# A decoder block for 2048 tokens: self attention's projections moved to four PSUM banks of their own in a new order, with idle transposes at the start

## The diff under test

- `kv0` to `kv3` and `q0` to `q3` accumulate in the four banks of `quad`, in an order and under two semaphores of their own (`proj_rdy`, `proj_out`). The two `acc` banks hold only transposes in these stretches. The instructions of stage 1 are put in a new order on TensorE, ScalarE, VectorE and GpSimd; TensorE also waits for the pieces of the weights one by one.
- The context buffer has four tiles in place of two. `fold_experts`, eight matmuls on weights alone, stands among the projections.
- TensorE transposes the identity 24 times before the first tile and 6 times after it, into a bank that is overwritten later.
- The first two tiles of x come by a DMA each. SyncE no longer begins by adding the starting values to the semaphores; GpSimd does it, after it made the identity.
- In the FFN, pieces 6 and 7 of the weights change places, the first `down` waits for its last piece in the middle, `norm(5)` stands ahead of `up03`, and ScalarE splits the next half's first weight pieces between the parts of the FFN's last quarter. GpSimd spreads its additions of beta.

```diff
-FIRST = ("*ln0 *ln1 *kv0 *ln2 *ln3 *kv1 *ln4 *ln5 *kv2 *ln6 *ln7 *kv3 "
-         "*q0 *ctx0 *ctx1 *q1 *ctx2 *ctx3 *q2 *ctx4 *ctx5 *q3 *ctx6 *ctx7 " + SELF_END)
-BETWEEN = (FFN + " *ln0 *ln1 latt3 up30 up31 up32 up33 *ln2 *ln3 *ln4 *ln5 *kv0 *kv1 *kv2 *q0 *q1 *ln6 *ln7 *kv3 "
-           "*ctx0 *ctx1 *q2 *ctx2 *ctx3 *ctx4 *q3 *ctx5 *ctx6 *ctx7 " + SELF_END)
+FIRST = ("*ln0 *ln1 *ln2 *ln3 *ln4 *ln5 *ctx0 *ctx1 *ln6 *ln7 "
+         "*ctx2 *ctx3 *ctx4 *ctx5 *ctx6 *ctx7 " + SELF_END)
+BETWEEN = (FFN + " *ln0 *ln1 latt3 up30 up31 up32 up33 *ln2 *ln3 *ln4 *ln5 *ctx0 *ctx1 *ctx2 *ctx3 *ln6 *ln7 "
+           "*ctx4 *ctx5 *ctx6 *ctx7 " + SELF_END)
...
+PROJ = [{name: n for n, name in enumerate(names.split())}
+        for names in ("kv0 kv1 q0 q1 kv2 q2 kv3 q3", "kv0 kv1 q0 kv2 q1 q2 kv3 q3")]
...
-        ctile = kt[:].rearrange("p (r d) -> p r d", r=2)
...
+        ctile = [kt[:, 0:D], kt[:, D:2 * D], prob[:, 4, :], prob[:, 5, :]]
...
-            for c in credited:
-                sp.sem_inc(c.sem, c.n0 * c.by)
...
+                if i == 0:
+                    sp.dma_start(x[:, 0, :], x_in[half, 0]).then_inc(x_ld[0].sem, 16)
+                    sp.dma_start(x[:, 1, :], x_in[half, 1]).then_inc(x_ld[4].sem, 16)
...
-                for n, source in enumerate((4, 5, 6, 0, 1, 2, 3, 7)):
+                for n, source in enumerate((4, 5, 6, 0, 1, 2, 7, 3)):
...
+            def proj_bank(half, name):
+                n = PROJ[half][name]
+                if n >= 4:
+                    pe.wait_ge(proj_out.sem, Place(1, half).at(proj_out, n - 3))
+                return quad[:, n % 4]
             def self_kv(half, m):
                 at = Place(1, half).at
-                if m == 0:
-                    pieces_split(Place(1, half), 1)
-                for i in (2 * m, 2 * m + 1):
+                to = proj_bank(half, f"kv{m}")
+                for t in range(2):
+                    i = 2 * m + t
                     evacuated(pe, at, A1[half][f"ln{i}"])
-                project_kv(at, A1[half][f"kv{m}"], m, xn_hi, xn_lo)
+                    for k in range(KC):
+                        if i == 0 and k % 2 == 0:
+                            pieces_split(Place(1, half), k // 2)
+                        w = slice(W_KV + k * 256, W_KV + (k + 1) * 256)
+                        ins = split_mm(to[:, t * 256:(t + 1) * 256],
+                                       xn_hi[:, k, i * P:(i + 1) * P], xn_lo[:, k, i * P:(i + 1) * P],
+                                       w_hi[:, w], w_lo[:, w], k == 0, k == KC - 1)
+                ins.then_inc(proj_rdy.sem, 1)
...
-                number = A1[half][f"q{n}"]
-                to = acc_bank(at, number) if k == 0 else acc[number % 2]
+                if s == 0:
+                    number = PROJ[half][f"q{n}"]
+                    to = proj_bank(half, f"q{n}") if k == 0 else quad[:, number % 4]
+                else:
+                    number = A1[half][f"q{n}"]
+                    to = acc_bank(at, number) if k == 0 else acc[number % 2]
...
+            def norms(half, i):
+                first_norm(half, i)
+                first_norm(half, i + 1)
+            def contexts(half, i):
+                transpose_ctx(half, i)
+                transpose_ctx(half, i + 1)
+            def idle_transposes(number):
+                for _ in range(number):
+                    nc.tensor.transpose(quad[:, 3, 0:P], ident[:], ident[:])
...
             def first_projections():
-                for m in range(CHUNKS):
-                    first_norm(0, 2 * m)
-                    first_norm(0, 2 * m + 1)
-                    self_kv(0, m)
-                for n in range(REP):
-                    self_queries(0, n)
-                    transpose_ctx(0, 2 * n)
-                    transpose_ctx(0, 2 * n + 1)
+                idle_transposes(24)
+                norms(0, 0)
+                idle_transposes(6)
+                self_kv(0, 0)
+                norms(0, 2)
+                self_kv(0, 1)
+                self_queries(0, 0)
+                norms(0, 4)
+                self_queries(0, 1)
+                contexts(0, 0)
+                self_kv(0, 2)
+                norms(0, 6)
+                self_queries(0, 2)
+                contexts(0, 2)
+                self_kv(0, 3)
+                contexts(0, 4)
+                fold_experts()
+                contexts(0, 6)
+                self_queries(0, 3)
 
             def second_projections():
-                first_norm(1, 4)
-                first_norm(1, 5)
-                for m in range(3):
-                    self_kv(1, m)
+                self_kv(1, 0)
+                norms(1, 4)
+                self_kv(1, 1)
                 self_queries(1, 0)
+                contexts(1, 0)
+                self_kv(1, 2)
+                contexts(1, 2)
                 self_queries(1, 1)
-                first_norm(1, 6)
-                first_norm(1, 7)
+                norms(1, 6)
+                self_queries(1, 2)
+                contexts(1, 4)
                 self_kv(1, 3)
-                transpose_ctx(1, 0)
-                transpose_ctx(1, 1)
-                self_queries(1, 2)
-                transpose_ctx(1, 2)
-                transpose_ctx(1, 3)
-                transpose_ctx(1, 4)
+                contexts(1, 6)
                 self_queries(1, 3)
-                transpose_ctx(1, 5)
-                transpose_ctx(1, 6)
-                transpose_ctx(1, 7)
...
-                    fold_experts()
...
-                    if i == 0:
-                        pieces_split(place, 6)
                     pe.wait_ge(y_free.sem, at(y_free, i - 1))
                     for f in range(INNER // P):
+                        if i == 0 and f in (0, 6):
+                            pieces_split(place, 5 if f == 0 else 7)
...
+                def next_piece(q, n, m):
+                    if q == 3 and half == 0:
+                        act.wait_ge(acc_rdy.sem, at(acc_rdy, A3[half][f"up3{m}"] + 1))
+                        split_piece(Place(1, 1), n)
...
+            for c in credited:
+                pool.sem_inc(c.sem, c.n0 * c.by)
```

More of the change, by code:

```diff
@@ L37 @@
 TURN = USES * CHUNKS
-ACC1 = 4 * NT + 6
+ACC1 = 3 * NT + 6
 ACC3 = NT + 7 * CHUNKS
@@ L226, in decoder_block @@
                                            "w23_lo_done", "f1g_hi_done", "f1g_lo_done"))
-        x_ld = [count(f"x_ld{i}", 0, 1, 0, 0, by=16) for i in range(4)]
+        x_ld = [count(f"x_ld{i}", 0, 1, 0, 0, by=16) for i in range(5)]
         gamma_ld = count("gamma_ld", 0, 0, 0, 1, by=16)
         x_st = [count(f"x_st{i}", 1, 0, 0, 1, by=16) for i in range(NT)]
-        ctx_ld = [count(f"ctx_ld{i}", 0, NT // 2, 0, 0, by=16) for i in range(2)]
+        ctx_ld = [count(f"ctx_ld{i}", 0, NT // 4, 0, 0, by=16) for i in range(4)]
         w_ld = [stack.enter_context(nc.semaphore(f"w_ld{i}")) for i in range(SRING)]
@@ L403, in _ @@
             load_attention_pieces(place, w_self, (3,))
+            load_ctx(0, 2)
+            load_ctx(0, 3)
             load_constants()
             load_attention_pieces(place, w_self, (4, 5))
-            for i in range(2, NT):
+            for i in range(4, NT):
                 load_ctx(0, i)
@@ L409, in _ @@
             place = Place(1, 1)
-            load_ctx(1, 0)
-            load_ctx(1, 1)
+            for i in range(4):
+                load_ctx(1, i)
             load_attention_pieces(place, w_self, (0, 1, 2))
@@ L594, in self_attention @@
                 at = place.at
-                evacuated(pe, at, A1[half]["kv2"])
-                evacuated(pe, at, A1[half]["kv3"])
+                pe.wait_ge(proj_out.sem, at(proj_out, PROJ[half]["kv3"] + 1))
                 for m in range(2):
@@ L607, in scores1 @@
                 def scores1(b):
-                    if b in (0, NSEQ // 2):
-                        for n in range(REP):
-                            evacuated(pe, at, A1[half][f"q{n + (REP if b else 0)}"])
+                    if b == 0:
+                        pe.wait_ge(proj_out.sem, at(proj_out, 8))
+                    if b == NSEQ // 2:
+                        for n in range(REP, 2 * REP):
+                            evacuated(pe, at, A1[half][f"q{n}"])
                     pe.wait_ge(kbd_done.sem, at(kbd_done, b + 1))
@@ L964, in first_projections @@
                 split_piece(place, 1)
[L965 to L979, removed]
+                norms_hi(0, 0)
@@ new lines, in first_projections @@
+                split_piece(place, 2)
+                self_kv(0, 0)
+                norms_hi(0, 2)
+                split_piece(place, 3)
+                self_kv(0, 1)
+                norms_hi(0, 4)
+                self_queries(0, 0)
+                self_queries(0, 1)
+                contexts_hi(0, 0)
+                split_piece(place, 4)
+                self_kv(0, 2)
+                norms_hi(0, 6)
+                act.wait_ge(const_ld.sem, 16 * N_CONST)
+                nc.scalar.copy(f1g_hi[:], f1g_raw).then_inc(f1g_hi_done.sem, 1)
```

(106 more changed lines are left out.)

109 lines of the change are left out of this document (64 added, 45 removed).

## What the kernel has to compute

```python
x = x + self_attention(layernorm(x), wq, wk, wv, wo)    # 32 heads of 16, 8 kv heads, causal
x = x + cross_attention(layernorm(x), ctx, Wq, Wk, Wv, Wo, q_norm_w, k_norm_w)
                                                         # 32 heads of 128, 8 kv heads, RMS norm of q and k
x = x + ffn(layernorm(x), ...)
# ffn: relu(h @ up_w) ** 2 @ down_w, plus (h @ fc1_w @ expert_w * sum(top2(h @ gate_w))) @ fc2_w,
#      and a layernorm with gamma and beta over their sum
```

## Where the time went without the edit

| | |
|---|---|
| time, median of three runs | 1674.78 us |
| the profiled execution's own time | 1673.2 us |
| span of its records | 1671.4 us |
| TensorE matmuls busy | 1602.9 us, 96% of the span |
| TensorE weight loads (they overlap the matmuls) | 1329.7 us, 80% |
| VectorE busy | 1116.7 us, 67% |
| ScalarE busy | 749.1 us, 45% |
| GpSimd busy | 632.5 us, 38% |
| mean granted clock of TensorE | 0.993 of full speed |
| chain that ended last, by engine | PE 81%, DVE 9%, POOL 4%, ACT 3%, issue 2%, DMA 1% |

### Profiler output for the unedited kernel

How to read it: one execution, slowest core, us unless ns; L and a number is a source line. 1 busy time by engine, 2 the same in 40 slices (tenths; PEclk the granted TensorE clock), 3 DMA queues, 4 the chain that set the end, 5 groups by cost and what they waited for, 6 DMA issues and landing times.

```text
span 1671.4 us, 40975 instructions
## 1 busy us (share of the span) xinstructions
PE 1602.9 (96%) x16856; PEld 1329.7 (80%) x16856; DVE 1116.7 (67%) x1983; ACT 749.1 (45%) x1402; POOL 632.5 (38%) x515
## 2 busy tenths in 40 slices
PE   5899999999999999989988899999999999999898
PEld 5566888888888888878876678888888888887797
DVE  4487766676666676884545868576676767668743
ACT  2575545444444444431225755355354544544221
POOL 3484424324243332570125834234233342435500
PEclk9999999999999999999999999999999999999999
DMA  4210102011020120121111102021020110202000
GB/s 169 64 42 4 46 21 63 6 56 53 10 63 13 49 68 1 52 82 51 44 59 58 38 1 65 2 63 44 19 63 1 62 44 19 69 13 63 33 15 26
DMA packets 26253, 71.57 MB, mean 43 GB/s; under 512 B 3136, under 2 KB 3392, under 8 KB 26176
## 3 DMA queue, kind: packets, MB, share of 16 engines
q1 hardware_dynamic: 26176, 70.48, 13.5%
HBM read 66.27 MB, written 4.19 MB: 42 GB/s over the span
## 4 chain that ended last, share of the span: by engine, by line
PE 81%; DVE 9%; POOL 4%; ACT 3%; issue 2%; DMA 1%; POOLq 0%; SPq 0%; DVEq 0%; ACTq 0%
PE acc L431 14%; PE acc L432 13%; PE acc L433 13%; PE y L431 9%; PE y L432 9%; PE y L433 9%; PE quad L712 5%; PE quad L741 4%; PE y L725 2%; POOL prob L1784 1%; POOL w_lo L1759 1%; DVE psum_ L1447 1%; POOL prob L1790 1%; DVE xn_lo L1258 1%; DVE kspace L1433 1%
## 5 line engine op out<-in xcount | busy, mean ns | idle before, releaser
L1763 POOL TENSOR_TENSOR qkrs<-qkve,mhalf 128x10 f32<-128x10 f32 x64 | 125.0, 1953 | 324.8 <-DVE qkve L1409 324.8
L431 PE MATMUL acc<-w_hi,xn_hi 128*128 128x512 f32 (+1 forms) x576 | 227.9, 396 | 10.5 <-DVE xn_lo L1258 10.5
L431 PE MATMUL y<-w_hi 128*128 128x512 f32 x576 | 228.3, 396 | 8.4 <-DVE x L1454 6.0
L433 PE MATMUL y<-w_hi,w_lo 128*128 128x512 f32 x576 | 224.5, 390 | 0.0
L432 PE MATMUL y<-w_lo,w_hi 128*128 128x512 f32 x576 | 224.4, 390 | 0.0
L432 PE MATMUL acc<-w_lo,xn_hi 128*128 128x512 f32 (+1 forms) x576 | 221.6, 385 | 0.0
L433 PE MATMUL acc<-w_hi,xn_lo 128*128 128x512 f32 (+1 forms) x576 | 219.8, 382 | 0.0
L1759 POOL TENSOR_TENSOR w_lo<-stage,w_hi 128x1024 fp32r<-128x1024 f32 (+1 forms) x88 | 171.3, 1955 | 85.0 <-ACT w_hi L900 80.9
L1334 DVE TENSOR_TENSOR x<-y,x 128x512 f32<-128x512 f32 x128 | 88.3, 690 | 141.8 <-PE y L433 141.8
L1403 DVE TENSOR_REDUCE qkss<-kspace 128x4 f32<-128x512 f32 x128 | 87.3, 682 | 108.8 <-ACT kspace L939 108.1
L431 PE MATMUL acc<-w_hi,cx_hi 128*128 128x256 f32 x512 | 149.7, 292 | 1.7 <-DVE xn_lo L1258 1.7
(11 more groups left out here) (145 smaller groups left out, 3766.0 us busy)
## 6 DMA issues: line engine op xcount, KB each, us to landing
stage<-in_w_cross SPq DMA_DIRECT2D x64, 512.0 KB, 3.5
stage<-in_w_cross SPq DMA_DIRECT2D x32, 256.0 KB, 2.9
stage<-in_w_ffn SPq DMA_DIRECT2D x16, 512.0 KB, 3.5
x<-in_x SPq DMA_DIRECT2D x8, 512.0 KB, 3.9
stage<-in_w_self SPq DMA_DIRECT2D x8, 512.0 KB, 4.6
kt<-in_ctx SPq DMA_DIRECT2D x16, 256.0 KB, 2.8
out_x<-x SPq DMA_DIRECT2D x16, 256.0 KB, 2.0
stage<-in_w_self SPq DMA_DIRECT2D x4, 256.0 KB, 4.2
```

Source lines behind the costliest of these rows:

```text
L431: nc.tensor.matmul(target, l_hi, r_hi, start=first, stop=False)
L433: return nc.tensor.matmul(target, l_lo, r_hi, start=False, stop=last)
L1763: return nc.gpsimd.tensor_tensor(target, source, mhalf[:, 0:width], ALU.pow)
```

## A guess before measuring

TensorE was taken to bound the kernel as a whole, but not where the change acts. The terms 6 + 1 + 1 + 4 + 0.5 made 12.5 us, taken as 11.5 us: 1663.3 us, range 1657 to 1671 us.

## Timing with the edit

Faster: a run takes 2.4% less time than it did.

The changed kernel takes 1632.75 us (median of 5 runs, 1631.10 to 1633.79), against 1673.44 us for the kernel before, measured beside it. The ratio is 0.9759, with a 95% interval of 0.9744 to 0.9775: 40.7 us less, where 11.5 us had been forecast and 1657 us was the low end of the range.

The account below looks back on a forecast made before the run.

Parts of the forecast that it names:

- That the gain lies in TensorE's gaps in stage 1: First 70 us: TensorE idles 23 us, about 12 us of it between transposes and projections taking turns in two banks.
- Half of the start's 12 us of gaps recovered: Start, between transposes and projections: 6 us recovered; the rest stays, as statistics, normalisation, transpose and split precede the first products.
- The matmuls themselves stay: Projections at the start: separate banks and queries filling gaps shorten TensorE's idle time, while the matmuls stay as they are.
- 4 us at the seam: Seam of the halves: four context buffers and the new order take about 4 of 9.4 us of TensorE waits.
- 0.5 us for the FFN: FFN: its small moves give perhaps 0.5 us.
- 1 us for the earlier start: Start: the first x tile alone comes sooner than two, an estimated 1 us saved, SyncE's shorter start included.
- 1 us for the idle transposes: Start: they may keep the clock up behind them, about 1 us if the 0.63 stretch from 22 to 26 us goes.
- 1 us lost in the attention behind: Attention behind the projections: some gain may come back as waits, so 11.5 us is taken of the 12.5 us sum.

## Looking back

### Why the prediction was right in direction and wrong by a factor of three and a half

**The main cause.** The change made the kernel 40.7 us faster (1673.44 to 1632.75 us) because TensorE stopped pausing between the projections of self attention, at the start and at the seam where the second half begins while the FFN of the first ends, and because it ran less work at half rate behind such pauses. The largest single piece that was measured is the four banks of their own: with the projections put back into the two transpose banks, and all else kept, the kernel took 1648.0 us, 15.3 us more (16.9 by the ratio). With two banks a transposed tile waits 0.34 us for ScalarE to empty the projection before it, and the next projection 0.48 us for VectorE, turn after turn; TensorE was busy for 4.17 of every 5 us from 20 to 40 us, and for 5.00 of 5 with four. The new order is the second piece: undone alone it cost 7 us (1639.75 us), undone together with the banks nothing more that is clear of the noise (1650.7 us). Banks and order are worth about 17 us together, the FFN's moves 5.9 us (1638.6 us without them). For the rest the stretches are known and not the parts, as told below.

**That the gain lies in TensorE's gaps in stage 1: right.** The start up to the first scores shrank from 67.9 to 50.1 us and the seam from 77.2 to 61.6 us; cross attention stayed at 519.8 and 519.9 us.

**Half of the start's 12 us of gaps recovered: too little, and the 12 us were only in part what they were taken for.** The sum took off 10.9 us as the time before the first transpose. That is the second tile's; the first one begins at 8.97 us:

```profile
8.97 1.09 PE L449 MATMUL acc<-ident,xn 128*128 128x128 f32 x4 [8.97 <-DVE xn L1278]
```

The gaps between the first keys and values (13.57 us) and the first scores are 11.7 us all the same, as another 2.4 us of waits lie ahead of these keys. The prediction put all of it down to turns in the two banks. Of the waits, 0.7 and 1.4 us are for ScalarE to empty a bank and 2.3 us for VectorE's low parts of context tiles; 5.0 us are for the low parts of the very tiles whose keys come next, which no bank removes: with the four banks alone added to the kernel before, TensorE waited 8.5 us in all for these low parts where it had waited 6.6. In the changed kernel, with the new order, 0.95 us of these 5.0 is left. 2.9 us of gaps are left: 8.8 us gone, not 6. The reason given for leaving half, that the chain of statistics, normalisation, transpose and split is still ahead of the first products, holds for the first two pairs alone: after the second keys TensorE stands still for 0.38 us of 32.7.

**"The matmuls themselves stay": their number does, their time does not.** This step accounts for about half of the miss. The sum priced gaps and gave 1 us to the clock. For the same work, without the idle transposes, TensorE's busy time fell by 16.0 us: about 10 us by the clock, and an estimated 6 because work without pauses overlaps more. At the seam the same 379 records took 64.95 us before, at a mean granted clock of 0.93, and 58.63 us after, at 1.00. At the start the kernel before took 4.9 us for the keys of the first pair of tiles and 4.4 us for those of the second, and the changed one 3.0 us each. The printed clock of 0.63 from 22 to 26 us in the kernel before was read as one dip worth 1 us; it was one of six such stretches, behind waits of 1.4 to 2.5 us each. Not every wait costs it: the third keys ran at full rate behind 2.08 us. By the Trainium skill, page "TensorE: Matmul & The Clock Gate", section "What's actually happening", "the default state is throttled, and activity releases the throttle", with 1.2 and 2.4 GHz as its two levels. The traces agree with the two levels: matmuls of 256 columns start 0.21 us apart where it is slow and 0.12 us apart in steady work.

**4 us at the seam: off by a factor of four.** It was taken from the three longest printed waits, 9.4 us. The idle time between the last latents and the first scores was 77.2 - 64.95 = 12.3 us and is now 3.0 us, so 9.3 us came from gaps, and 6.3 us from busy time. Three stretches at 0.50 there, 10.2 us of work, make 5.1 of the 6.3.

**0.5 us for the FFN: wrong.** It runs twice. Its moves removed waits of 2.5 and 1.3 us in each half, with a stretch at half clock behind the first of them, and putting the old FFN back alone cost 5.9 us (1638.6 us).

**1 us for the earlier start, 1 us for the idle transposes: too small up to the first scores, right in size at most for the whole.** With one DMA for both tiles and SyncE's increments put back the kernel took 1633.8 us, 1.0 us more, and its first scores came 2.2 us later; 1.5 us of that are hidden by the clock of the traced execution, as the next paragraph tells. Without the idle transposes it took 1631.5 us, no slower: its first scores came 0.7 us later, though its first keys ran at half rate, because the second keys wait for the normalisation of tile 3, until 15.7 or 15.8 us, in either case. In the kernel before the idle transposes alone gave 2.7 us (ratio 0.9984, 0.9974 to 0.9994).

**1 us lost in the attention behind: it looks right and is luck.** It was to come back as waits. The first self attention took 111.6 us against 110.2 in the traces, but what is longer is the work: the granted clock is 0.51 from 149.7 to 153.2 us. The second half's took 110.1 us, as before. In all eleven traces a self attention took 110.1 or 110.2 us without such a stretch and 111.6 or 111.7 with one, whatever the kernel.

**What stays open.** Banks, order and FFN are about 23 us when undone; the start, the idle transposes and the context tiles cost 1 us at most each when undone singly. Yet with banks and order of the kernel before the changed kernel is still 22.6 us faster than it. The traces say where: 9.1 us up to the first scores, 5.5 us at the seam and 8.9 us in the two stretches of the FFN, less 1.5 us of clock in the first self attention. They don't say by which part. The FFN's own moves are 5.9 us of it; the remaining 17 us must lie in parts that cover for one another: an earlier start, full rate from the first tile, four context tiles, finer waits for weight pieces, and the weight pieces and statistics moved inside the FFN's last quarter. The trace of that kernel has its third pair of tiles at 18.4 us where the kernel before has it at 26.0, so 7.5 us are won before it. The finer waits and the moves inside the last quarter weren't tried alone.

### What to carry to other kernels

Price a gap on TensorE with the work behind it: look at the granted clock and the distance between matmuls after each wait, and count what half rate costs there, before saying that the matmuls stay. Where producers and consumers took turns in two buffers, a new order alone gave nothing clear of the noise (1650.7 against 1648.0 us); it gave 7 us once the buffers were separate. So look whether a wait is for a buffer or for data: separate buffers remove the first kind, and a new order the second. A part whose removal from the finished kernel costs nothing clear of the noise (idle transposes, four context tiles, early start) may still have been worth something in the old one, as the idle transposes were (2.7 us), so undoing single parts doesn't add up to the whole. And look at the clock of both traces before a difference of 1 or 2 us is explained.

### What the runs showed of the hardware that was not expected

- The printed clock can miss a slow stretch at the start. In the kernel before the window from 13.5 to 19.4 us prints 1.00, while until 18.0 us its keys run at 0.21 us per matmul of 256 columns; only the spacing of the matmuls tells it.
- Work on the identity doesn't always hold the rate through waits. In the kernel before, 24 such transposes until 6.7 us were followed by waits of 2.12 and 1.27 us for tiles of x, the next window printed 0.72, and the keys began at half rate. The changed kernel with its old start showed the same, with waits of 1.94 and 1.28 us. In the changed kernel, where x came at 3.8 us, the wait between its first two tiles was 0.17 us, and the keys began at full rate, though they waited 1.91 us for low parts.
- One stretch at half clock is worth 1.5 us here and comes without a change of the work: the same self attention took 110.1 or 110.2 us, and 111.6 or 111.7 in the traces where the granted clock fell once within it. Undoing the start, the idle transposes or the context tiles changed the median time by 1.0 to 1.5 us, no more than that.
- A normalisation on VectorE takes 0.55 us alone and took 2.57 us in the changed kernel, beside GpSimd's split of a weight piece that had begun 0.07 us ahead of it and lasted 2.35 us; in the kernel without idle transposes it was 2.59 us beside 2.37. With the old order, where GpSimd makes that split later, the same normalisation took 0.55 us, and the second keys began 5.0 us behind the first in place of 6.7: there the new order costs 1.7 us, which a later split alone might give back; that wasn't tried. The Trainium skill, page "SBUF — State Buffer", section "SBUF: two separate sides", tells of an exclusive lock on a port pair that VectorE (in some of its operations) and GpSimd share: whichever starts first holds it for its whole instruction. The trace agrees with it, and the second keys wait for this very tile, with or without the idle transposes.
